# A selective scan on eight cores: halved state sums on TensorE, three of 24 scaled copies on VectorE

## What was changed

VectorE makes three of the 24 scaled copies of every octet after the first (the last blocks of the fourth state), behind the third, sixth and eighth scan of the octet before; ScalarE makes the other 21. The sums of a quad are issued in two halves of 384 tokens, the first behind the transposes of one item, the second behind those of the next, and the skip product of each half goes with it. The number of matmuls stays.

```diff
-        VECTOR_FIRST, VECTOR_COPIES = 16, 0
+        VECTOR_FIRST, VECTOR_COPIES = 16, 3
...
-            def sum_quad(quad):
+            def sum_half(quad, c):
                 pair, m, j = quad // (2 * QUADS), quad // 2 % QUADS, quad % 2
                 q = 2 * pair + j
                 if m == 0 and q >= 2:
 
                     pe.wait_ge(sums_read, q - 1)
                 pe.wait_ge(weighted, QUAD * (quad + 1))
-                for c in range(2):
-                    for g in range(QUAD):
-                        last = nc.tensor.matmul(ps[STRIP * g:STRIP * (g + 1), 2 * j + c, 0:HALF],
-                                                strip_sum[:, :], hc[:, quad % 2 * QUAD + g, c * HALF:(c + 1) * HALF],
-                                                start=(m == 0), stop=False)
+                for g in range(QUAD):
+                    last = nc.tensor.matmul(ps[STRIP * g:STRIP * (g + 1), 2 * j + c, 0:HALF],
+                                            strip_sum[:, :], hc[:, quad % 2 * QUAD + g, c * HALF:(c + 1) * HALF],
+                                            start=(m == 0), stop=False)
                 if m == QUADS - 1:
                     pe.wait_ge(ends_in[j], ends_through(q))
-                    for c in range(2):
-                        last = nc.tensor.matmul(ps[:, 2 * j + c, 0:HALF], skip[:, STEPS[q][2], :],
-                                                u[:, j, c * HALF:(c + 1) * HALF], start=False, stop=True)
-                last.then_inc(summed, 1)
-
-            for n in range(LAST + LAG):
+                    last = nc.tensor.matmul(ps[:, 2 * j + c, 0:HALF], skip[:, STEPS[q][2], :],
+                                            u[:, j, c * HALF:(c + 1) * HALF], start=False, stop=True)
+                if c:
+                    last.then_inc(summed, 1)
+
+            for n in range(LAST + LAG + 1):
                 if n < LAST:
                     make_drive(n)
-                if n >= LAG and (n - LAG) % QUAD == QUAD - 1:
-                    sum_quad((n - LAG) // QUAD)
+                for c in range(2):
+                    if n >= LAG + c and (n - LAG - c) % QUAD == QUAD - 1:
+                        sum_half((n - LAG - c) // QUAD, c)
```

## The program it belongs to

```python
def selective_scan(u, delta, A, Bm, Cm, D):
    dA = jnp.exp(jnp.einsum('bdl,dn->bldn', delta, A))
    dBu = jnp.einsum('bdl,bnl,bdl->bldn', delta, Bm, u)
    def comb(c1, c2):
        a1, h1 = c1
        a2, h2 = c2
        return (a1 * a2, a2 * h1 + h2)
    _, h = jax.lax.associative_scan(comb, (dA, dBu), axis=1)
    y = jnp.einsum('bldn,bnl->bdl', h, Cm)
    return y + D[None, :, None] * u
...
yf = mamba_branch(xz2, m_conv_w, m_conv_b, m_xproj_w, m_dtproj_w, m_dtproj_b, A_log, m_D)
yb = mamba_branch(jnp.flip(xz2, -1), m_conv_w, m_conv_b, m_xproj_w, m_dtproj_w, m_dtproj_b, A_b_log, m_D)
out = yf + jnp.flip(yb, -1)
```

## The kernel as it stood

| | before |
|---|---|
| time, median of 3 runs | 2565.82 us (2555.85 to 2633.05) |
| time of the profiled execution | 2558.86 us |
| its span, slowest core | 2557.1 us |
| busy over the span: TensorE, VectorE, ScalarE, GpSimd | 77%, 55%, 74%, 48% |
| first and last start of a scan | 616.2 and 1418.7 us |

### Profiler output for the unedited kernel

How to read it: one execution, slowest core, us unless ns; L and a number is a source line. 1 busy time by engine, 2 the same in 40 slices (tenths; PEclk the granted TensorE clock), 3 DMA queues, 4 the chain that set the end, 5 groups by cost and what they waited for, 6 DMA issues and landing times. The chain is left out here.

```text
span 2557.1 us, 44688 instructions; the slowest of 8 cores (2535.3 to 2557.1 us)
## 1 busy us (share of the span) xinstructions
PE 1968.4 (77%) x17834; PEld 1275.9 (50%) x17834; DVE 1416.5 (55%) x1332; ACT 1898.1 (74%) x2745; POOL 1234.2 (48%) x1611
## 2 busy tenths in 40 slices
PE   5689634643666767666777683999999999988999
PEld 3579511322444444434444462555555555547999
DVE  5577479994888888888888483000000000014675
ACT  4675366665999999999999154999999999972221
POOL 3000025643888888899999314444444444430000
PEclk8799866555998888898888896999999999997999
DMA  3000112228424242444441412000000000011121
GB/s 104 0 13 35 68 70 111 89 96 197 108 68 109 71 110 66 134 111 130 117 119 50 146 56 95 24 23 23 24 23 21 21 22 23 23 38 44 66 67 43
DMA packets 101198, 176.48 MB, mean 69 GB/s; under 512 B 14224, under 2 KB 63784, under 8 KB 99776
## 3 DMA queue, kind: packets, MB, share of 16 engines
q1 hardware_dynamic: 100992, 173.64, 23.1%
HBM read 119.79 MB, written 52.94 MB: 68 GB/s over the span
## 5 line engine op out<-in xcount | busy, mean ns | idle before, releaser
L1230 POOL TENSOR_TENSOR s_hc<-s_h,s_crep 128x768 f32<-128x768 f32 x384 | 698.0, 1839 | 124.2 <-DVE s_h L1270 121.1
L1844 ACT ACTIVATE s_probs<-s_ps 128x1536 f32<-128x1536 f32 (+1 forms) x512 | 642.8, 1312 | 86.9 <-PE s_ps L1886 86.9
L1128 PE MATMUL s_ps<-s_ident,s_scaled 128*128 128x128 f32 x2304 | 353.8, 299 | 262.2 <-DVE s_h L1270 233.6
L1834 POOL TENSOR_TENSOR s_probs<-s_probs,s_mask 128x96 f32<-128x96 f32 (+2 forms) x1152 | 345.4, 326 | 382.1 <-ACT s_probs L1844 382.1
L1162 ACT ACTIVATE s_scaled<-s_duT,s_bT 128x256 f32<-128x256 f32 x1136 | 497.3, 512 | 11.7 <-DMA s_duT<-duT 11.4
L1270 DVE TENSOR_TENSOR_SCAN s_h<-s_decay,s_carry,s_ps 128x768 f32<-128x768 f32 x256 | 451.8, 1803 | 74.3 <-PE s_ps L1128 48.3
L1128 PEld LDWEIGHTS s_ps<-s_ident,s_scaled 128*128 128x128 f32 x2304 | 273.2, 151 | 384.7 <-DVE s_h L1270 310.7
L1886 PE MATMUL s_ps<-s_q,s_k 128*128 128x288 bf16 (+8 forms) x3456 | 394.1, 253 | 38.4 <-DMA s_k<-kparts 38.2
L1886 PEld LDWEIGHTS s_ps<-s_q,s_k 128*128 128x128 bf16 x3456 | 261.3, 98 | 293.8 <-issue 191.4
L1866 DVE COPY s_y<-s_ps 128x288 f32<-128x288 f32 x64 | 29.3, 458 | 675.0 <-PE s_ps L1904 675.0
L1904 PE MATMUL s_ps<-s_probs,vaug 128*3 128x288 f32 (+7 forms) x6912 | 391.2, 336 | 5.9 <-POOL s_probs L1834 5.8
(11 more groups left out here) (229 smaller groups left out, 2607.3 us busy)
## 6 DMA issues: line engine op xcount, KB each, us to landing
s_delta<-delta SPq DMA_DIRECT2D x96, 384.0 KB, 11.2
expert_raw<-in_W_dram SPq DMA_DIRECT2D x16, 1024.0 KB, 7.0
s_k<-kparts SPq DMA_DIRECT2D x128, 81.0 KB
u<-s_u SPq DMA_DIRECT2D x8, 1152.0 KB, 4.7
delta<-s_big SPq DMA_DIRECT2D x16, 576.0 KB, 3.0
duT<-xpad SPq DMA_DIRECT2D x16, 576.0 KB, 4.6
s_duT<-duT SPq DMA_DIRECT2D x12, 768.0 KB, 6.4
s_crep<-bc SPq DMA_DIRECT2D x96, 96.0 KB, 2.6
```

The costliest lines, as they stand in the source:

```text
L1128: last = nc.tensor.transpose(drive(n)[:, k * P:(k + 1) * P], scaled[:, octet % 2, k, i, :, :].rearrange("p s c -> p (s c)"), ident[:, :])
L1230: pool.tensor_tensor(hc[:, n % RING, :], h[:, n % RING, :], crep[:, m, :], ALU.mult).then_inc(weighted, 1)
L1834: last = pool.tensor_tensor(corner, corner, kept, ALU.mult)
L1844: act.activation(probs[:, n % PROBS, :, 0:width], ps[:, at:at + UNIT_BANKS, 0:width], ACT.Exp, scale=HEAD_DIM ** -0.5).then_inc(probs_done, 1)
```

## A guess before measuring

ScalarE bounds the scan at 16.7 us an octet; relieved, VectorE limits forwards at 13.9 + 0.8 + 1.1 = 15.8 us. Gaining 24 x 0.9 = 22 us, less a few, and next to nothing backwards, gives 2546 us, between 2520 and 2568.

## Measured

The kernel now needs 1.9% more time.

The changed kernel took 2610.12 us (median of 4 runs, 2606.0 to 2675.74) against 2585.34 us for the kernel before (median of 4, 2555.85 to 2633.05). The comparison gives a ratio of 1.0187 (95% interval 1.0131 to 1.0244): 1.9% slower, where 2546 us, a little faster, was forecast. The profiled execution took 2606.0 us, its span is 2603.9 us. The first scan starts at 625.4 us and the last at 1474.4, 849.0 us apart; before it was 1418.7 - 616.2 = 802.5. So the 47 us lie in the scan stage and nothing outside it needs an explanation.

The account below looks back on a forecast made before the run.

Parts of the forecast that it names:

- ScalarE was the limit: In the scan, ScalarE busy 100 of 100 us; three copies fewer per octet take its need from 16.7 to 15.4 us.
- the last copy would stall each boundary for 1.1 us: VectorE's third copy, behind the octet's last scan, holds the next octet's first transposes; VectorE idles 1.1 us per boundary.
- octets of 15.8 us forwards and 16.6 backwards: Predicted octet times in the scan after the change, set by VectorE's work and boundary idle time, against 16.7 us before.
- the halves were worth nothing alone: Halved sums remove a TensorE burst that made scans wait, but ScalarE was never held by it: no gain alone.
- the new balance: In the scan with three copies moved, ScalarE needs 15.4 us an octet and VectorE 15.8 forwards, the new limit.
- three copies cost VectorE 0.27 us each: Each copy VectorE takes over in an octet costs it 4.3 / 16 = 0.27 us, three together 0.8 us.
- a way to a loss with nearly this price: VectorE's copies slow beside GpSimd, 0.53 us each: octets 16.6 us forwards, 17.4 backwards, kernel 17 us later; no separate chance.
- a gain of 22 forwards and nothing backwards: Scan stage: 24 forward octets gain 0.9 us each, 22 us, less a few for imperfect overlap; backwards next to nothing.
- the additions of the forward result: In the backward direction, VectorE's additions, 19.0 us over 24 octets, add 0.8 us an octet, making 16.6 us.

## Review

### Why the prediction was wrong

**The cause, measured.** The changed kernel ran 1.9% slower because at each boundary between octets VectorE's scans found no drive ready. The third copy of an octet stands behind the octet's last scan, so TensorE can turn nothing of the next octet before it, and then one half of the sums stands between the transposes of the first and the second item. Both parts are shown by undoing them. With the same three copies behind the second, fourth and sixth scan the kernel took 0.9826 of the time before, 85 us less than the changed one. With the copies left and only this half of the sums moved back behind the transposes of the octet before it took 1.002 of the time before, 41 us less. Neither part of the change is a loss by itself in another place: halves without copies measured 1.0044 with 1 inside the interval, early copies with whole sums 0.994.

The traces say where the time went. The idle time before scans is summed over the 47 octets behind the first, by the item's place in its octet; the first two columns are the time from the first scan to the first backward one, and from there to the last.

| kernel | forwards, us | backwards, us | idle before first, second, other scans, us |
|---|---|---|---|
| before | 402.7 | 399.8 | 40.6, 9.7, 64.9 |
| changed | 410.6 | 438.4 | 61.4, 41.0, 0.3 |
| changed, the one half moved back | 388.9 | 412.0 | 50.0, 0.0, 4.5 |
| late copies, sums whole | 406.6 | 423.5 | 52.6, 0.0, 30.4 |
| copies earlier, halved sums | 373.6 | 393.6 | 12.8, 17.4, 1.4 |

The kernel before had as much idle time (it cost nothing, as ScalarE set the pace there) and less work on VectorE, busy for 320.0 of 380 us forwards against 334.3 in the changed kernel. Another way by which moving the half could have helped is small: GpSimd, whose buffers come free with the sums, waited 4.4 us for TensorE in the changed kernel.

**That ScalarE was the limit, and would be relieved.** Right. It was busy for 380 of 380 us with all 24 copies and halved sums, and with three copies fewer it began to wait: for scans to free its decay buffers, 44.5 us before decays in the changed kernel where there had been 2.2.

**That the last copy would stall each boundary for 1.1 us.** Right in kind, and for the copy alone in size: with the half of the sums moved back, 50.0 us over 47 boundaries are 1.06 us each. As the sum of all that a boundary costs in this change it failed: the changed kernel lost 2.2 us at each, since the half of the sums had been left out. In this kernel, forwards (640 to 1020 us) and backwards (1036 to 1416 us), VectorE's busy time is the third number with a count, and its scans in the same stretches follow:

```profile
640.00:1020.00 380.00, 253.80 (x1814) 145.11 (x1814) 334.30 (x245) 352.45 (x703) 322.90 (x178) 0.93 0.37 90
...
1036.00:1416.00 380.00, 253.74 (x1706) 146.12 (x1703) 330.50 (x235) 328.26 (x652) 317.37 (x174) 0.88 0.39 103
```

```profile
L1270 DVE TENSOR_TENSOR_SCAN s_h<-s_decay,s_carry,s_ps 128x768 f32<-128x768 f32 x121 | 212.8, 1796 | 29.4 <-PE s_ps L1128 28.0 <-ACT s_decay L1201 1.4
L1270 DVE TENSOR_TENSOR_SCAN s_h<-s_decay,s_ps 128x768 f32<-128x768 f32 x57 | 96.8, 1735 | 16.4 <-PE s_ps L1128 14.8 <-ACT s_carry L1176 1.3
...
L1270 DVE TENSOR_TENSOR_SCAN s_h<-s_decay,s_carry,s_ps 128x768 f32<-128x768 f32 x102 | 179.7, 1797 | 29.1 <-PE s_ps L1128 21.3 <-ACT s_decay L1201 7.7
L1270 DVE TENSOR_TENSOR_SCAN s_h<-s_decay,s_ps 128x768 f32<-128x768 f32 x64 | 108.8, 1736 | 21.4 <-PE s_ps L1128 18.8 <-ACT s_decay L1201 2.4
```

Forwards 178 scans make 22.25 octets of 17.1 us: 334.3 / 22.25 = 15.0 busy and 2.05 idle. Backwards 166 scans make 20.75 octets of 18.3 us: 15.9 busy and 2.4 idle. The prediction had octets of 15.8 us forwards and 16.6 backwards, with 14.7 and 15.5 busy and 1.1 idle. Some 1.0 to 1.3 us an octet of the miss is idle time and 0.3 to 0.4 is busy time. Two sets of transposes, not one, are late at a boundary, since both drive buffers are empty there, and the second stands behind a half of the sums.

**That the halves were worth nothing alone and only made the new balance reachable.** The first half of this held (1.0044). The second is the step that failed: it put the halved sums at nothing as the change places them, and I had checked the number of matmuls and not their place. Sums in one piece stood behind the transposes of an octet's last item, where TensorE would have waited anyway. Cut in two, the second piece of every even quad moved to the worst place in the octet. The stage from first to last scan lasts 830 us with late copies and whole sums, 849 with halves, and 801 when only this piece is moved back: the piece alone costs 48 us, more than the whole loss of 47.

**That three copies cost VectorE 0.27 us each.** That price was taken from the first octet, where GpSimd had nothing to do. Beside GpSimd's multiplications one took 0.56 us on average. The prediction had a way to a loss with nearly this price, 0.53 us a copy, which ended at 2583 us. It isn't the main cause: with the copies earlier one still took as long and the kernel was 85 us faster. Three copies at 0.29 us more would be 0.9 us an octet, of which 0.3 to 0.4 us shows as busy time, since a copy's row starts before the scan ahead of it has ended. The Trainium skill, page "SBUF — State Buffer", section "Who interferes with whom", says that VectorE in a two-port mode, which a `tensor_scalar` such as this copy can enter, and GpSimd exclude each other for a whole instruction. The trace agrees: with GpSimd idle a copy took 0.34 us, and 140 of the 141 later ones ended 0.15 to 0.24 us behind the end of a GpSimd instruction. That the copies were in such a mode no run shows.

**What the clock did.** At one boundary of the changed kernel TensorE had stood idle for 2.69 us and its next six transposes took 1.51 us instead of 0.87; the granted clock, the third number from the end, was 0.50 there, the level of 1.2 GHz. With the half moved back, at a boundary with 1.98 us of idle time, it was 1.00, 2.4 GHz, and twelve transposes took 1.50 us (the second row):

```profile
813.20:814.70 1.50, 1.50 (x10) 1.17 (x14) 0.00 (x0) 1.50 (x4) 1.50 (x1) 0.50 0.18 47
...
846.60:848.20 1.60, 1.50 (x12) 1.29 (x12) 0.66 (x1) 1.60 (x4) 1.60 (x1) 1.00 0.01 5
```

The first six transposes of an octet took over 1.2 us at 23 of the 47 boundaries of the changed kernel and at 5 with the half moved back. Idle time right before them doesn't decide it alone: of 34 boundaries of the changed kernel with 2.5 us of it or more, 13 had the short duration. The Trainium skill, page "TensorE: Matmul & The Clock Gate", section "What's actually happening", says that the throttled state is the default and activity releases it. The trace agrees at the boundary shown, where the low level stands behind idle time. Over the stage the changed kernel's granted clock was 0.93 forwards and 0.88 backwards, against 0.89 and 0.90 before: higher in one direction, lower in the other. Moving the half back took away 11.4 us of idle time before first scans and 41.0 before second ones; how much of either is the clock's and how much the order of the instructions was not separated, and stays open.

**Backwards.** Of the 47 us the changed kernel lost 8 forwards and 39 backwards, where the prediction had a gain of 22 forwards and nothing backwards. Some 0.4 us an octet of the difference between the directions is idle time, and the additions of the forward result account for 21.2 / 24 = 0.9 us, which the prediction had at 0.8. Even with the half moved back the forward half gained 14 us and the backward half lost 12, which is why that kernel comes out level with the one before. No run took the additions or GpSimd's multiplication by the gate away, so what else is dearer backwards stays open.

### What to carry to other kernels

When work is moved to another engine, ask where in that engine's order its last piece stands and who waits for that piece: with halved sums the same three copies gave 1.7% of gain when the last stood two scans earlier, and 1.9% of loss when it stood at the end of the group. When a burst on an in-order engine is cut in two, look at what now stands between the pieces; here a piece between the first two items of a group cost 48 us more than the same piece in a gap that existed anyway. Price an instruction from a stretch in which its neighbours are busy, not from the prologue.

### What the runs showed of the hardware

A copy of 256 columns on VectorE takes 0.34 us when GpSimd is idle. Beside GpSimd's multiplications of 1.8 us its time is set by when they end: of 141 copies in the changed kernel 140 ended 0.15 to 0.24 us behind the end of a GpSimd instruction, and behind 136 of these ends GpSimd's next instruction followed without a pause. So a copy as a rule waits for the multiplication under way and gets its turn between two that follow on each other. The dearest of this kernel began 0.02 us after the start of a multiplication of 1.81 us, ended 0.16 us after it, and took 1.95 us:

```profile
1361.89 1.81 POOL L1219 TENSOR_TENSOR s_y<-s_y,s_gate 128x768 f32<-128x768 f32 x1
1361.91 1.95 DVE L1241 TENSOR_SCALAR s_scaled<-s_duT,s_bT 128x256 f32<-128x256 f32 x1
```

I had not expected a copy to last 4.80 us. With one copy an octet, a copy begun at 1280.40 us saw two multiplications of GpSimd end without getting its turn, and ended 0.14 us behind the third, the last of a run, at 1285.06; two others on that core took 5.25 and 4.82 us in the same way. Why these passed over the first two ends, when nearly all others did not, no run shows. The section of the Trainium skill named above has an exclusive lock held for one instruction; the 140 copies agree with it.
